# An attention and mixture-of-experts layer: batch 0's entry, the last walk's order and the experts' start are laid out anew

**Profiler page.** The page is one execution under the profiler, slowest core; times in us unless marked ns, Lnnn a source line. Parts: engine busy times, 40 slices in busy tenths (PEclk is TensorE's granted clock), DMA queues, the critical chain, the costliest instruction groups (busy, mean ns, idle before and its releaser), DMA issues. The chain is left out here.

```text
span 767.9 us, 15338 instructions
## 1 busy us (share of the span) xinstructions
PE 608.3 (79%) x4062; PEld 366.0 (48%) x4062; DVE 534.7 (70%) x2186; ACT 384.0 (50%) x816; POOL 350.3 (46%) x535
## 2 busy tenths in 40 slices
PE   2588899899999997999999995743688777787740
PEld 1233345446545544545545452332577666665630
DVE  1577668678889988789989993479376555666530
ACT  2326576576776784676786675522233322333310
POOL 3504343253352351352352432210688887888870
PEclk9967999999999999899999998895699999999985
DMA  3445517228228128128227106650499888855557
GB/s 113 122 126 156 141 35 202 69 90 226 81 79 226 66 89 218 62 77 217 81 84 194 64 3 187 187 177 34 112 204 206 186 178 182 192 94 93 93 63 226
DMA packets 75197, 100.52 MB, mean 131 GB/s; under 512 B 8800, under 2 KB 69600, under 8 KB 71904
## 3 DMA queue, kind: packets, MB, share of 16 engines
q1 hardware_dynamic: 61872, 77.36, 35.6%
q0 software_dynamic: 12288, 18.88, 14.5%
q10 hardware_dynamic: 944, 3.21, 1.2%
HBM read 68.22 MB, written 35.00 MB: 134 GB/s over the span
## 5 line engine op out<-in xcount | busy, mean ns | idle before, releaser
L1033 DVE CUSTOM_DVE_ANT_0 junk<-ps_max,causal 128x512 bf16<-128x512 f32 (+3 forms) x512 | 226.3, 484 | 42.9 <-PE ps_max L737 40.0
L474 POOL TENSOR_SCALAR_AFFINE_SELECT pT<-pT 128x256 f32<-128x256 f32 (+1 forms) x320 | 116.3, 371 | 237.9 <-ACT pT L593 235.6
L593 ACT ACTIVATE pT<-ps_exp 128x512 f32<-128x512 f32 x320 | 179.8, 593 | 83.1 <-PE ps_exp L753 82.1
L737 PE MATMUL ps_max<-Ks,Qs 96*128 96x512 bf16 (+3 forms) x512 | 128.3, 315 | 16.5 <-DMA Qs<-parts_d 8.3
L753 PE MATMUL ps_exp<-Qs,Ks 99*128 99x512 bf16 (+3 forms) x512 | 125.2, 307 | 9.3 <-DMA Qs<-npT 8.1
L1149 POOL DMA_INDIRECT acc_d<-ys,dst_idx x64 | 101.5, 1585 | 26.6 <-issue 17.0
L768 PE MATMUL ps_pv<-pT,Va 128*32 128x512 f32 (+3 forms) x1024 | 98.8, 458 | 2.6 <-ACT oT L527 2.6
L737 PEld LDWEIGHTS ps_max<-Ks,Qs 96*128 96x128 bf16 x512 | 43.9, 100 | 117.9 <-DVE rowmax L1033 50.5
L1139 POOL DMA_INDIRECT xe<-table_d,src_idx x64 | 63.5, 993 | 40.4 <-DVE src_idx L1164 21.2
L1303 PE MATMUL ps_h<-xeT,expert_weights 128*96 128x128 f32 x512 | 72.1, 287 | 0.0
L1188 DVE SCALAR_TENSOR_TENSOR gated<-th,ps_h 96x128 f32<-96x128 f32 x64 | 18.1, 283 | 70.5 <-ACT th L1236 70.5
(11 more groups left out here) (151 smaller groups left out, 989.6 us busy)
## 6 DMA issues: line engine op xcount, KB each, us to landing
parts_d<-part SPq DMA_DIRECT2D x96, 128.0 KB
Ks<-parts_d SPq DMA_DIRECT2D x16, 384.0 KB, 4.3
Qs<-parts_d SPq DMA_DIRECT2D x16, 384.0 KB, 5.3
expert_weights<-in_L_ffn_gate_proj_dram SPq DMA_DIRECT2D x64, 96.0 KB, 2.5
expert_weights<-in_L_ffn_up_proj_dram SPq DMA_DIRECT2D x64, 96.0 KB, 2.9
expert_weights<-in_L_ffn_down_proj_dram SPq DMA_DIRECT2D x64, 96.0 KB, 3.1
table_d<-row SPq DMA_DIRECT2D x8, 640.0 KB, 3.3
xa<-in_L_attn_x_dram SPq DMA_DIRECT2D x8, 512.0 KB, 6.5
```

Source lines behind the costliest of these rows:

```text
L474: pool.affine_select(out=diag, in_=diag, compare_op=ALU.is_ge, fill=0.0, base=0, pattern=[[0, blocks], [1, P]], channel_multiplier=-1)\
L593: act.activation(dst, src, ACT.Exp, scale=SCALE).then_inc(s_exp, 1)
L737: mm = pe.matmul(ps_max[n % MBANKS][:, at:at + w], Qs[par][0:KROWS, h, P * qb:P * qb + P], Ks[par][0:KROWS, h, 0:w], start=True, stop=True)
L1033: dve.tensor_tensor_reduce(junk[:, o:o + w], ps_max[n % MBANKS][:, at:at + w], causal[:, T - w:T], 1.0, 0.0, ALU.add, ALU.max, rowmax[:, q ...
```

**Old kernel.**

| What | Before |
|---|---|
| median of 3 runs | 769.38 us |
| the profiled execution, time / span | 769.69 / 767.9 us |
| TensorE busy | 608.3 us (79%) |
| VectorE busy | 534.7 us (70%) |
| ScalarE busy | 384.0 us (50%) |
| GpSimd busy | 350.3 us (46%) |
| first score matmul starts | 39.88 us |
| last search of the tail ends, index matmul starts | 537.00 us |
| first gather starts | 538.24 us |

**Computes.**

```python
# x is (8, 512, 256), float32
x = x + attn(layernorm(x))        # 16 heads of 16, causal softmax
x = x + moe(layernorm(x))         # 64 experts, the 8 best of each token, at most 128 tokens an expert

def _moe(x, router_weight, gate_proj, up_proj, down_proj):
    probs = softmax(xf @ router_weight)
    topw, topi = top_k(probs, 8)
    topw = topw / topw.sum(axis=-1, keepdims=True)
    ...                            # the first 128 tokens of each expert, in token order, are taken
    h = silu(xe @ gate_proj) * (xe @ up_proj)
    ye = h @ down_proj
    out = zeros((m, d)).at[tok].add(ye[se, posc] * weight)
```

**Change tried.** The weights of the attention are loaded by the sync queue behind the x rows, not by ScalarE's queue; ScalarE does one activation on zeros ahead of everything. Batch 0's queries, keys and values use six PSUM banks, its parts are stored one by one as they are ready, and its first eight heads are loaded in two groups of four, keys by the sync queue and queries by ScalarE's. The fills with ones write two bf16 at a time. In the last step of the walk (i = 8) own tables hold the jobs: batch 6's projection, norm, logits, choices and searches stand one to two pairs sooner, and its count and searches leave the tail. Batch 7's x rows and batch 6's table are sent between the loads of the experts' weights. Experts 0 and 1 have their last product, joint rows and weighting directly behind their own first products.

```diff
+        LAST_JOBS = [
+            (0, 0, "yT", 0, -2), (0, 1, "yT", 1, -2), (0, 3, "proj", 0, -2), (0, 4, "npT", 3, -1),
+            (1, 1, "proj", 1, -2), (2, 3, "x2T", 0, -2), (3, 0, "x2T", 1, -2), (3, 2, "lg", 0, -2),
+            (4, 1, "ch", 0, -2), (5, 4, "o", 0, -1), (6, 0, "o", 1, -1), (6, 1, "o", 2, -1), (6, 2, "o", 3, -1),
+        ]
...
+        LAST_DVE = {
+            (0, 0): [("neg0", 3, -1), ("neg1", 3, -1), ("neg2", 3, -1), ("neg3", 3, -1)],
+            (0, 3): [("proj", 0, -2), ("count", 0, -3), ("proj", 1, -2)],
+            (1, 1): [("stat2", 0, -2), ("stat2", 1, -2), ("stat2", 2, -2), ("stat2", 3, -2), ("aggr2", 0, -2)],
+            (1, 4): [("find", 0, -3), ("shift2", 0, -2), ("find", 1, -3), ("find", 2, -3), ("find", 3, -3),
+                     ("find", 4, -3), ("find", 5, -3)],
+            (3, 3): [("top8", 0, -2), ("cut", 0, -2), ("choose", 0, -2), ("find", 6, -3), ("w0", 0, -2)],
+            (4, 0): [("w1", 0, -2), ("w2", 0, -2), ("find", 7, -3), ("w3", 0, -2), ("keep", 0, -3)],
+            (4, 2): [("count", 0, -2), ("find", 0, -2), ("find", 1, -2), ("find", 2, -2), ("find", 3, -2)],
+            (5, 4): [("o", 0, -1), ("o", 1, -1), ("o", 2, -1), ("o", 3, -1)],
+            (7, 4): [("find", 4, -2), ("find", 5, -2), ("find", 6, -2), ("find", 7, -2), ("keep", 0, -2)],
+        }
...
+        FIRST_BANK = {("qk", 2): 2, ("qk", 3): 3, ("v", 0): 4, ("v", 1): 5}
...
+        banks = ps_jobs + ps_max[0:2] + ps_exp
...
+            sp.dma_start(xa[:, :, :], x_v[0]).then_inc(s_xa, 16)
+            sp.dma_start(wqkv[:, :, :], w_attn.rearrange("(a p) n -> p a n", p=P)).then_inc(s_w, 16)
...
-                def store_parts(b, k):
-
-                    due(sp, s_p3, 4, b, k + 1)
+                def store_parts(b, k, each=False):
+
+                    if not each:
+                        due(sp, s_p3, 4, b, k + 1)
                     for n in range(3):
+                        if each:
+                            sp.wait_ge((s_p1, s_p2, s_p3)[n], k + 1)
...
+                        if first_batch and half == 0:
+                            sp.wait_ge(s_pst, PST // 2)
+                            for heads, n in FIRST_HEADS:
+                                for run in RUNS:
+                                    load_rows(sp, 0, 0, 0, run, "K", heads, (s_first, s_stk[0])[n])
+                            sp.wait_ge(s_stk[0], STK)
+                        if first_batch and half == 1:
+                            load_stacks(0, 0, 1, PST)
...
                 if isinstance(i, int) and i == B:

+                    sp.wait_ge(s_x2, 2 * (B - 1))
+                    sp.dma_start(xb[:, :, :], x_v[B - 1]).then_inc(s_xb, 16)
                     sp.wait_ge(s_sT, NF * (B - 1))
-                    for e in range(WRING // 2, WRING):
+                    for e in range(WRING // 2, WRING // 2 + 4):
                         load_expert(sp, e)

             walk(sp, body)
-            sp.wait_ge(s_x2, 2 * (B - 1))
-            sp.dma_start(xb[:, :, :], x_v[B - 1]).then_inc(s_xb, 16)
             sp.wait_ge(s_top, 15 * (B - 1))
             sp.dma_start(table_v[B - 2], row[:, :, :]).then_inc(s_rowst, 16)
+            for e in range(WRING // 2 + 4, WRING // 2 + 8):
+                load_expert(sp, e)
             sp.wait_ge(s_x2, 2 * B)
             sp.dma_start(acc_v[B - 1], x2[:, :, :]).then_inc(s_x2st, 16)
+            for e in range(WRING // 2 + 8, WRING):
+                load_expert(sp, e)
...
-                    pool.memset(Ks[1][KROWS:P, :, :], 1.0).then_inc(s_ones[1], 1)
+                    pool.memset(Ks[1][KROWS:P, :, :].bitcast(F32), TWO_ONES).then_inc(s_ones[1], 1)
...
+            act.activation(junk[:, 0:1], spread[:, 0:1], ACT.Identity).then_inc(s_table, 1)
...
             dve.wait_ge(s_dst, 1)
             for e in range(E):
                 hidden(e)
+                if e < 2:
+                    weigh(e)
                 if e + 1 < E:
                     match(e + 1)
                 else:
                     dve.tensor_copy(dst_idx[:, e:E], dst[:, e:E]).then_inc(s_si, 1)
-                if e:
+                if e > 2:
                     weigh(e - 1)
...
                 gate_up(e)
-                if e:
+                if e < 2:
+                    project(e)
+                elif e > 2:
                     project(e - 1)
-                if e >= 2:
-                    joint(e - 1)
+                if e == 1 or e > 2:
+                    joint(max(e - 1, 1))
```

More of the change, by code:

```diff
@@ L14 @@
+import struct
 from contextlib import ExitStack
@@ L71 @@
 KB_OF_PART = ((0, 3), (1, 2))
+TWO_ONES = struct.unpack("<f", struct.pack("<I", 0x3F803F80))[0]
 WRING = 24
@@ L180, in attention @@
         s_spread = sem("spread_filled")
+        s_table = sem("activation_table_in")
+        s_first = sem("first_heads_in")
         s_zero = sem("zeros_ready")
@@ L291, in attention, with table @@
         }
+        LAST_JOBS = [
[3 rows of a table added]
+        ]
+        LAST_ACT = {
[5 rows of a table added]
+        }
[10 more added lines that the diff above has]
+            (7, 4): [("find", 4, -2), ("find", 5, -2), ("find", 6, -2), ("find", 7, -2), ("keep", 0, -2)],
+        }
+        LAST_POOL = {(1, 3): [("rstd2", 0, -2)]}
+        def table(i, usual, last):
+            return last if isinstance(i, int) and i == B else usual
         TAKEN = {"xnT": (s_xnT, 2), "qk": (s_rest, 4), "v": (s_v, 2), "npT": (s_npT, 4), "o": (s_y, 4),
@@ L296, in attention, with bank_of @@
         BANK = {(name, k): n % 2 for n, (_, _, name, k, _) in enumerate(JOBS)}
+        FIRST_BANK = {("qk", 2): 2, ("qk", 3): 3, ("v", 0): 4, ("v", 1): 5}
+        def bank_of(name, k, b):
+            n = BANK.get((name, k), 0)
+            return FIRST_BANK.get((name, k), n) if isinstance(b, int) and b == 0 else n
+        banks = ps_jobs + ps_max[0:2] + ps_exp
         def there(rep, off):
@@ L315, in walk, with load_rows @@
                 body(i, i)
+        def load_rows(eng, b, par, half, run, side, heads=slice(0, H // 2), done=None):
+            row, q_slot, k_slot, blocks = run
+            m, st, slot = (1, Ks, k_slot) if side == "K" else (0, Qs, q_slot)
+            h0 = half * H // 2
+            src = parts_d[b, m, half, slot:slot + blocks, :, heads, :]
+            eng.dma_start(st[par][row:row + 2 * D * blocks - 1:2, h0 + heads.start:h0 + heads.stop, :],
+                          src.rearrange("n d h t -> (n d) h t")).then_inc(done or s_stk[half], 16)
+        FIRST_HEADS = ((slice(0, GH), 0), (slice(GH, 2 * GH), 1))
         block = ctx.enter_context(nc.Block())
@@ L320, in _ @@
         def _(sp):
+            sp.dma_start(xa[:, :, :], x_v[0]).then_inc(s_xa, 16)
+            sp.dma_start(wqkv[:, :, :], w_attn.rearrange("(a p) n -> p a n", p=P)).then_inc(s_w, 16)
+            sp.dma_start(wp[:, :, :], w_proj.rearrange("(a p) n -> p a n", p=P)).then_inc(s_w, 16)
+            sp.dma_start(wr[:, :, :], w_router.rearrange("(a p) n -> p a n", p=P)).then_inc(s_w, 16)
             def body(i, rep):
@@ L340, in load_stacks @@
                     due(sp, s_pst, PST, b, stored, apart=s_passed)
[L341 to L348, removed]
+                    for run in RUNS:
+                        for side in "KQ":
+                            load_rows(sp, b, par, half, run, side)
+                if on(1) and not (isinstance(i, int) and i <= 0):
                     due(sp, s_xn, TT, i, TT)
@@ L369, in body @@
                     if on(1):
[L370 to L373, removed]
+                        store_parts(i + 1, 2 * half, first_batch)
+                        store_parts(i + 1, 2 * half + 1, first_batch)
+                        if first_batch and half == 0:
+                            sp.wait_ge(s_pst, PST // 2)
+                            for heads, n in FIRST_HEADS:
+                                for run in RUNS:
+                                    load_rows(sp, 0, 0, 0, run, "K", heads, (s_first, s_stk[0])[n])
+                            sp.wait_ge(s_stk[0], STK)
+                        if first_batch and half == 1:
+                            load_stacks(0, 0, 1, PST)
                 if on(0):
@@ L476, in body @@
                                 .then_inc(s_msk, 1)
-                        for name, k, off in POOL_AT.get((p, f), ()):
+                        for name, k, off in table(i, POOL_AT, LAST_POOL).get((p, f), ()):
                             if not there(rep, off):
@@ L502, in _ @@
         def _(act):
-            act.dma_start(wqkv[:, :, :], w_attn.rearrange("(a p) n -> p a n", p=P)).then_inc(s_w, 16)
-            act.dma_start(wp[:, :, :], w_proj.rearrange("(a p) n -> p a n", p=P)).then_inc(s_w, 16)
-            act.dma_start(wr[:, :, :], w_router.rearrange("(a p) n -> p a n", p=P)).then_inc(s_w, 16)
+            act.wait_ge(s_zero, 1)
+            act.activation(junk[:, 0:1], spread[:, 0:1], ACT.Identity).then_inc(s_table, 1)
             act.wait_ge(s_vones, 2)
@@ L514, in take @@
```

(42 more changed lines are left out.)

**After the run.** Change in run time: +0.62%.

The change made the kernel slower by 0.6%: 773.22 us median (7 runs, 768.95 to 776.0) against 768.17 us (7 runs, 764.84 to 772.04), a ratio of 1.0062 with a 95% interval of 1.0032 to 1.0092. The profiled execution of after took 768.95 us (span 767.2).

What follows compares the result with a forecast made beforehand. The prediction took the kernel to stand on a chain, not on a busy engine, at entry, tail and experts. Its terms of -6.5, 0, -5 and -3.3 summed to -14.8 of 769.4 us: predicted 755 us, range 749 to 762.

Steps and rivals of the forecast that it cites:

- entry -6.5: Before first score matmul: it comes 8 us earlier, a late second half of heads gives back about 1.5; net -6.5.
- last step 0: Last walk step, TensorE idling 11.46 us for batch 6's x2: no gain, as x rows issue where they were; 0.
- tail -5: Tail: x2's 2.22 us wait for batch 7's rows and the top-8's wait behind batch 6's searches go; -5 us.
- experts -3.3: Start of the experts, paced by GpSimd: the first scatter's 3.90 us wait for the first weighted output shrinks; -3.3 us.
- The strongest way to no gain: Moved norm, logits and choices delay last exponentials by 5 us, second half of stacks gives back 4 more; then 764 us.

**Why the prediction was wrong.**

The prediction was 755 us (749 to 762) from four terms: entry -6.5, last step 0, tail -5, experts -3.3. Measured were 773.22 us against 768.17 us, 0.6% slower.

The main cause is that two of the three parts lose: the new order of experts 0 and 1, and the new order of the walk's last step. Each takes back about what the entry gains. The entry alone has a ratio of 0.9910 to the kernel before (0.9873 to 0.9947); with the last step added 0.9996 (0.9974 to 1.0018), with the experts added 0.9984 (0.9966 to 1.0002), with both, which is the change, 1.0062; the experts' part alone makes the kernel before 1.03% slower. The parts add up: -0.9, +0.9 and +0.7% make +0.7, and 0.6 was measured.

The stages of each profiled run, in us, worked out as differences of timeline rows. The columns between changed and experts alone are kernels that hold only the named parts of the change. Weight load: the experts' first one; sum: start of TensorE's second projection of batch 6, after the wait for that batch's sum; oT: last copy of batch 7's attention values.

| Stage | before | changed | entry alone | entry, experts | entry, last step | experts alone |
|---|---|---|---|---|---|---|
| start to first score matmul | 39.9 | 31.9 | 31.4 | 32.8 | 33.1 | 41.0 |
| to first weight load | 419.9 | 416.1 | 418.3 | 419.3 | 418.6 | 419.4 |
| to sum | 23.4 | 22.0 | 22.9 | 21.9 | 22.2 | 23.3 |
| to oT | 14.6 | 24.7 | 14.7 | 14.7 | 26.5 | 14.0 |
| to first gather | 40.3 | 36.9 | 39.8 | 39.8 | 36.3 | 40.7 |
| to third scatter | 20.6 | 26.7 | 19.5 | 26.7 | 19.4 | 26.7 |
| to last scatter | 188.7 | 188.8 | 188.5 | 188.4 | 188.2 | 189.3 |

Point by point:

- **Entry, -6.5: right in size.** The first score matmul was to come 8 us sooner and does by 8.0; with the entry alone the time gains 0.9%, about 7 us. That the 8 is met so closely is partly luck, as the prediction named only some 3 us for the stores, 1.9 for the issues and 1.28 for the table load: the loads of the stacks start 5.0 us sooner (26.02 for 31.01), and from there to the first score matmul it takes 3.0 us less. The second half of the heads was to come late and give back 1.5 us; it doesn't, as after the first score matmul no wait of TensorE for a load of these stacks is seen, and a later product of the exponentials, at 138.05 before, stands at 128.15.
- **Experts, -3.3: wrong, and the first main step that failed.** I read one wait of GpSimd, 3.90 us ahead of the first scatter, and took all that follows as paced by GpSimd. The first scatter does wait less (1.76 us), but the second and third wait 3.62 and 5.43, for 0.53 and 0.30 before. With expert 0's last product directly behind its own first ones, TensorE waits there 1.07 us for the hidden rows before it may begin expert 1, and 1.00 with expert 1; the weighting on VectorE, now ahead of the match for the next expert, holds that match back, so that TensorE waits 0.94 us for expert 2's match where it didn't before. Expert 2's last product again stands behind the first products of expert 3, so the third scatter still pays for the step between them. Two of the four steps between first products grow from 3.54 and 3.48 to 5.36 and 6.59 us, one more from 2.57 to 4.32, where the products still ran at the lower of the clock's two levels. The third scatter comes 26.7 us after the first gather, not 20.6, and from there GpSimd's pace of 3.19 us for each expert keeps the delay to the end. Put on the kernel before by itself the new order cost 1.03%.
- **Last step, 0: wrong, the second step that failed.** I counted the walk as zero: batch 6's projection stands three fills sooner, and what waited then runs behind it. But the wait for batch 6's sum ends when the rows are in, and no sooner for that order: 22.0 us after the first weight load, and 21.9 and 22.9 in the two kernels with the new entry and the old last step. So the three fills of scores and values that were done ahead of it now stand behind it. From batch 6's sum to the last oT it took 14.6 us before and takes 24.7; with only this part undone it is 14.7 again. TensorE keeps its order: batch 6's logits and choices stand ahead of the last values, and TensorE waits 2.65 us for the choices at 490.48, before 3.78 us of values. The Trainium skill's page "PSUM — Partial Sum Buffer", section "Engine vs sequencer instructions", says that ScalarE's, VectorE's and GpSimdE's queues are strictly first in, first out, and that matmuls start and complete in program order; the trace agrees, the values being held at 490.80 until the choices are through. TensorE's rows split the 10.1 us: batch 6's transposes, logits and choices with their waits take 6.5 us ahead of the last values where they took 0.6, and the remaining 4.2 are mostly the three fills. The wait for batch 6's rows, which the sync queue issues behind 36 loads of weights, makes it worse: with the entry and these rows loaded ahead of the experts' weights, the new order took 2.3 us longer than the old from the first weight load to the first gather, and with the rows late 7.6. What each of the moved jobs would give back by itself was not run.
- **Tail, -5: right mechanism, smaller.** Batch 7's sum waits for no rows, and the top-8 follows its logits at once; from the last oT to the first gather it is 36.9 us in place of 40.3, so -3.4. This gain and the loss above belong together, as the choices, the count and the searches that left the tail went into the last step.
- **The strongest way to no gain** named the delay of the last exponentials with 5 us. The delay up to the last oT is 10.1 us, and 5.2 up to the first gather, with the shorter wait and tail taken off. Its other term, 4 us for a late second half of the heads, did not come, and it had nothing of the experts.

The traces add up to 0.7 us in favour of the changed kernel, while its median is 5 us above. The changed kernel's trace is its fastest execution, 4.3 us below its median, and that of before is 1.5 us above its own, which makes up the difference. In the changed kernel's trace the walk from first score to first weight load, which the change doesn't touch in steady state, took 416.1 us where the three other kernels with the new entry in the table took 418.3 to 419.3: that is 2 to 3 us of it. Where the other executions of the changed kernel are longer stays open, as they left no trace.

**What to carry to other kernels.**

Here a wait ahead of the first item of a pipeline was shortened by running that item alone, and the second and third paid for it. Look out for this when the engine in the middle takes its work in order and has nothing else to put under the latency. Before work is moved sooner in an engine's list, ask what it waits for and what then stands behind it: a job that depends on a late load belongs behind the work that ends the stage. And look at who issues that load; here one queue, busy with weights for 17 us, held the rows that the last step waited for. The shortest time of all kernels here, 755.41 us or 1.3% below before, is that of the new entry with these rows ahead of the weights and the last step and the experts left as they were.

**What the runs showed of the hardware.**

The sync queue issues weight loads about 0.47 us apart, and 36 of them kept everything behind them waiting: batch 6's rows were issued at 465.00 in the changed kernel, 17 us after the first weight load at 447.94.

```profile
465.00 0.43 SPq L416 DMA_DIRECT2D xb<-in_L_attn_x_dram  x1
```

When these rows were put ahead, a wait of 8.3 us for the rows of maxima behind the same weights came into view. The Trainium skill's page "DMA: Bandwidth & Descriptors", section "Anatomy of one DMA — SWDGE (gpsimd) path", says that DMA engines do not wait on semaphores and that such a wait happens on the issuing sequencer before dispatch; the trace agrees where the queue waits: in the changed kernel it issued nothing from 467.77 until batch 6's second sum had ended at 474.57, and then, in order, that sum's store at 474.60, batch 7's rows at 475.04 and the next weights at 475.59.

TensorE's granted clock fell to 0.50, the level of 1.2 GHz, in the tail, and stayed there in the first experts. In the kernel before it was 0.99 from 505 to 515 us, with the engine busy for 4.29 of the 10 us, and 0.50 from 515 to 552; from 525 to 535 the engine was busy for 0.77 us. From first gather to third scatter it was 0.66 in the kernel before and 0.53 in the changed one. The same eight products took 1.97 us at the lower level and 1.06 at the higher (2.4 GHz). Between the first products of expert 0 and those of expert 3 TensorE waited 1.25 us in all before and 4.39 us after the change, and the clock rose later in the order with more waits: the first products at the higher level are those of expert 3 before and of expert 4 after. No run took the waits and the clock apart.
